# Moving the FFN ahead of the scores in each attention round

### Which function is being tuned?

```python
# x: (16, 4096, 1024) f32; all weights 1024 x 1024; LoRA rank 16
def attn(x):
    q, k, v = x @ Wq.T + bq, x @ Wk.T + bk, x @ Wv.T + bv
    scores = einsum('bqk,bsk->bqs', q, k) / sqrt(1024)
    masked = where(causal, abs(scores), -inf)       # scores * sign(scores)
    return softmax(masked) @ v @ Wo.T + bo
def ffn(x):
    return x @ int4(kernel) + bias + (x @ a) @ b    # int4: round to 16 levels
x = x + layernorm(attn(layernorm(x)))
x = x + layernorm(ffn(layernorm(x)))
```

### What was edited?

TensorE's round becomes: FFN of tile i-2, scores of tile i+1, values of tile i. VectorE's round becomes: sums of the values product, `xa_evac`, `attn_out`, `attn_out2`, then all of `ffn_out` of tile i-2, and only then the row maxima of tile i+1. Before, the row maxima stood ahead of `ffn_out`, with `xa_evac` placed inside them or ahead of them by the size of the tiles. ScalarE writes `h2` of tile i-1 behind the first two chunks of scores (and behind `finish_y`, which follows the second), not behind the first five.

```diff
@@ tensor_prog
             for i in range(NB):
+                if 0 <= i - 2 and i < NB - 2:
+                    ffn(t, i - 2)
                 if i + 1 < NB:
                     scores(t, i + 1)
-                if 0 <= i - 2 and i < NB - 2:
-                    ffn(t, i - 2)
                 if 0 <= i < NB:
                     values(t, i)
@@ vector_prog
             for i in range(NB):
-                first = i + 1 >= NB or BORD[i + 1][1] < 5
-                early = first or NCH[i + 1] <= (4 if BORD[i - 1][1] < 4 else 3)
                 here = i >= 2 and i < NB - 2
                 if 0 <= i - 1:
                     attn_stats(v, i - 1)
-                    if first and here:
+                    if here:
                         xa_evac(v, i - 2)
                     attn_out(v, i - 1)
-                    if early and not first and here:
-                        xa_evac(v, i - 2)
                     attn_out2(v, i - 1)
-                if i + 1 < NB:
-                    row_max(v, i + 1, i - 2 if here and not early else None)
                 if here:
                     ffn_out(v, i - 2)
+                if i + 1 < NB:
+                    row_max(v, i + 1)
@@ row_max
-        def row_max(v, i, xa):
+        def row_max(v, i):
             for c in range(NCH[i]):
                 wd = min(512, 128 * (tile + 1) - 512 * c)
-                if c == NCH[i] - (1 if NCH[i] > 5 else 2) and xa is not None:
-                    xa_evac(v, xa)
                 v.wait_ge(abs_d, CS[i] + c + 1)
@@ scalar_prog
                 if i + 1 < NB:
-                    for c in range(min(5, NCH[i + 1])):
+                    for c in range(min(2, NCH[i + 1])):
                         scores_abs(s, i + 1, c)
                         if c == min(2, NCH[i + 1]) - 1 and i >= 3:
                             finish_y(s, i - 3)
...
                 if 0 <= i + 1 < NB:
-                    for c in range(5, NCH[i + 1]):
+                    for c in range(2, NCH[i + 1]):
                         scores_abs(s, i + 1, c)
                     softmax(s, i + 1)
```

More of the change, by code:

```diff
@@ L748, in vector_a @@
             elif kind == "S":
-                row_max(v, a, None)
+                row_max(v, a)
             elif kind == "C" and a in ((1, 3) if c else (1, 3, 5, 7)):
```

### Where does the old version spend its time?

One profiled execution on the slowest core, in us unless ns is written; L12 is line 12 of the kernel. 1 busy time (PEld: TensorE's weight loads), 2 busy tenths in 40 slices (PEclk: granted clock), 3 DMA queues, 4 the chain that ended last, 5 costly groups with the idle time before them and its releaser, 6 DMA issues.

```text
span 1708.6 us, 27689 instructions; the slowest of 8 cores (1705.9 to 1708.6 us)
## 1 busy us (share of the span) xinstructions
PE 1688.3 (99%) x8555; PEld 786.4 (46%) x8555; DVE 991.9 (58%) x1840; ACT 655.7 (38%) x855; POOL 314.4 (18%) x950
## 2 busy tenths in 40 slices
PE   7999999999999999999999999999999999999998
PEld 3544444444444444444444444444444444444443
DVE  4777775555413455555565666676666665554555
ACT  3543333333213343433343434444443343433351
POOL 0431111111000111121212222222222212111112
PEclk9999999999999999999999999999999999999999
DMA  9888889795231344554455465677654445434332
GB/s 298 275 233 224 222 222 253 199 263 148 63 104 38 68 99 128 126 143 116 127 139 121 125 172 146 178 210 210 178 124 120 124 123 125 116 90 113 98 89 84
DMA packets 347378, 257.69 MB, mean 151 GB/s; under 512 B 271777, under 2 KB 304929, under 8 KB 343138
## 3 DMA queue, kind: packets, MB, share of 16 engines
q1 hardware_dynamic: 301298, 177.52, 43.3%
q10 hardware_dynamic: 45936, 78.40, 13.5%
HBM read 122.70 MB, written 67.11 MB: 111 GB/s over the span
## 4 chain that ended last, share of the span: by engine, by line
PE 96%; DMA 2%; DVE 1%; issue 0%; ACT 0%; SPq 0%; POOL 0%; ACTq 0%; DVEq 0%; POOLq 0%
PE S L556 27%; PE O L578 26%; PE F L610 12%; PE S L477 11%; PE F L513 6%; PE O L513 6%; PE F L614 2%; DMA wst<-wk 1%; PE F L578 1%; PE O L499 1%; PE F L499 1%; DMA g_scr<-Gst 1%; PE X L590 1%; PE O L360 0%; PE F L360 0%
## 5 line engine op out<-in xcount | busy, mean ns | idle before, releaser
L556 PE MATMUL S<-hT,Gq 128*128 128x512 bf16 (+3 forms) x2240 | 452.8, 361 | 0.0
L578 PE MATMUL O<-V,PT 128*128 128x512 bf16 x2048 | 452.3, 379 | 0.1
L1050 ACT ACTIVATE SA<-S,cq 128x512 f32<-128x512 f32 (+3 forms) x288 | 186.1, 651 | 507.6 <-PE S L556 485.1
L556 PEld LDWEIGHTS S<-hT,Gq 128*128 128x128 bf16 x2240 | 215.2, 98 | 237.5
L578 PEld LDWEIGHTS O<-V,PT 128*128 128x128 bf16 x2048 | 200.2, 98 | 242.1 <-issue 1.3
L477 PE MATMUL S<-hT,M 128*128 128x512 bf16 x1024 | 231.1, 379 | 0.6 <-ACT Gst L1021 0.5
L610 PE MATMUL F<-W,h2T 128*128 128x512 bf16 x976 | 220.4, 379 | 0.2 <-DVE xr L888 0.2
L828 DVE TENSOR_REDUCE st<-SA 128x1 f32<-128x512 f32 (+3 forms) x288 | 175.2, 634 | 65.1 <-ACT SA L1050 57.9
L1059 ACT ACTIVATE P<-SA,st 128x1280 bf16<-128x1280 f32 (+13 forms) x104 | 142.3, 1369 | 68.6 <-DVE st L837 65.7
L477 PEld LDWEIGHTS S<-hT,M 128*128 128x128 bf16 x1024 | 99.8, 98 | 120.7 <-issue 1.5
L997 ACT ACTIVATE h<-xr,stA 128x1024 bf16<-128x1024 f32 x56 | 69.4, 1240 | 219.1 <-DVE junk L763 207.9
(11 more groups left out here) (145 smaller groups left out, 1353.2 us busy)
## 6 DMA issues: line engine op xcount, KB each, us to landing
xr<-x SPq DMA_DIRECT2D x124, 512.0 KB, 4.6
y<-xr ACTq DMA_DIRECT2D x63, 512.0 KB, 2.6
Gq<-g_scr SPq DMA_DIRECT2D x63, 256.0 KB, 3.1
g_scr<-Gst ACTq DMA_DIRECT2D x60, 256.0 KB, 3.3
h_scr<-hT SPq DMA_DIRECT2D x8, 1024.0 KB, 8.0
v_scr<-V ACTq DMA_DIRECT2D x8, 1024.0 KB, 8.6
hT<-h_scr ACTq DMA_DIRECT2D x8, 1024.0 KB, 5.1
V<-v_scr ACTq DMA_DIRECT2D x8, 1024.0 KB, 5.0
```

Of the source, the lines that this page charges most:

```text
L556: mm = t.matmul(out=SR[(j + 2) % 3][:, 0:wd], lhsT=gq(i)[:, dc * 128:(dc + 1) * 128], rhs=hT[:, sl * 4096 + dc * 512:sl * 4096 + dc * 512 ...
L578: mm = t.matmul(out=values_pair(i)[:, hh * 512:(hh + 1) * 512], lhsT=PT[:, (i % 2) * 4096 + blk * 128:(i % 2) * 4096 + (blk + 1) * 128], r ...
L1050: s.activation(out=SA[:, c * 512:c * 512 + wd], in_=SR[(j + 2) % 3][:, 0:wd], func=AF.Abs, bias=cq[:, seq * 32 + tile:seq * 32 + tile + 1] ...
```

### How long did it take before?

| | before |
|---|---|
| time, median of 3 (lowest to highest) | 1710.63 us (1710.02 to 1711.58) |
| the profiled execution's own time | 1710.19 us |
| its span on the slowest core | 1708.6 us |
| TensorE busy | 1688.3 us (99%) |
| VectorE, ScalarE, GpSimd busy | 991.9, 655.7, 314.4 us |
| chain that ended last | TensorE 96%, DMA 2%, VectorE 1% |
| granted TensorE clock, mean | 0.999 |
| all waits of TensorE named in the trace | 11.2 us for ScalarE's weight casts at the start; 0.5 us and 0.2 us later |

### What was expected?

TensorE, 99% busy at full clock, was taken to bound the second phase, so the change could hardly gain. Late h2T (2.7 us) and late xaT (1.2 us) summed to 3.9 us lost: 1714.6 us, range 1710.3 to 1719.5.

### Faster or slower?

The kernel now needs 0.86% more time.

The changed kernel took 1725.82 us (median of 4, 1725.26 to 1726.55), against 1710.94 us for the kernel before on the same chip: 1.0086 times as long, 95% interval 1.0074 to 1.0099, or 14.9 us slower. The spans of the eight cores lie between 1718.2 and 1723.9 us (before: 1705.9 to 1708.6). Times are medians of all executions of a kernel; where in one of them the cores of a die ran at a lower clock, the ratio leaves it out, and it raises the median by 2.5 us for the kernel with ScalarE's part alone and by at most 0.5 us elsewhere.

A forecast was written before the change was run, and what follows sets the result against it.

The forecast's parts named there:

- h2T late in three rounds: FFNs of sequence 1's tiles 11, 10 and 17 wait for h2T, ready about 14.0 us after the values: 2.7 us.
- xaT late in two: At sequence 0's tiles 0 and 1, TensorE waits for xaT about 0.6 us each, 1.2 us together.
- the first term: Late h2T ahead of the FFN in three rounds of sequence 1: stalls of 0.7, 0.9 and 1.1 us, 2.7 us in all.
- its three terms: h2T's arrival after a tile's values: finish_y's end at 9.5 us, h2 1.2, transpose landing 3.0 after issue; about 14.0 us.
- the three waits that were foreseen: Waits for h2T in sequence 1 at tiles 11, 10 and 17 (followed by tile 0): 0.7, 0.9 and 1.1 us.
- After the first stall: Sequence 1's tile 10, following tile 11's stall, was given 13.1 us before its FFN against about 14.0 needed: 0.9 us.

### Why was the prediction wrong?

The prediction said 1714.6 us (1710.3 to 1719.5) by two losses: h2T late in three rounds, 2.7 us, and xaT late in two, 1.2 us. The measured time is 1725.8 us. The direction and the mechanism were right; the step that failed is the first term, sized at 2.7 us in three FFNs and measured at 9.2 us in seven, and a further loss of 3.4 us behind it, the clock's, was put at nothing.

**The main cause.** With the FFN ahead of the scores, the FFN of a tile has one scores less between the tile's values and itself. Its input h2T is ready 10.7 us after the round's scores began, if these have 8 key blocks or more: 6.0 us until ScalarE starts h2, 1.4 until the transpose is issued, 3.3 until the first matmul. TensorE bridges that time only where scores and values together have 25 key blocks or more (0.427 us each). Seven FFNs of the slowest core waited 9.2 us in all, where the kernel before had no such wait: five with 19 to 23 blocks, 7.3 us, on every core alike, and two with 25 blocks, 1.9 us, whose transposes landed late. Moving h2 back behind five chunks of scores, with all else as changed, made it 36.8 us in 19 waits and 1761.6 us, at the rounds where the block count puts them. Going back to the old order in eight of the 64 rounds took 9.2 us of waiting for h2T down to 0.8, but made a new wait of 3.2 us at the border, so the time fell to 1723.0 us only; in nine rounds, with that wait at 1.3 us, the kernel took 1719.6 us. Ten waits, two of them for h2T, account for the 8.5 us that were left on its slowest core. VectorE's new order was not run alone; in the changed kernel TensorE's waits for VectorE past the start are the 0.7 us for xaT.

**h2's start.** The prediction put h2 behind finish_y's end, 5.4 us after the scores began. The trace after has 6.0: the issue of the store of y stands between the two in ScalarE's program, 0.6 us. The row of finish_y alone doesn't show that; the row of the DMA issue behind it does. From the transpose's issue to the matmul it was 3.3 us and not 3.0, and from h2's start to that issue 1.4 and not 1.2. So h2T was usable 14.8 us after the values (4.1 for the FFN and 10.7), where the prediction said about 14.0 (its three terms add up to 13.7). Its figures for TensorE's work in these rounds were also 0.2 to 0.3 us above 4.1 us and 0.427 us a block. Together these 1.0 us lengthened the three waits that were foreseen and made waits of 0.8 and 0.6 us in the two rounds of 23 blocks, which had been taken as safe. The 1.4 and 0.4 us in two rounds of 25 blocks came from transposes that were at the matmul 5.0 and 4.3 us after their issue; the prediction took the median for all.

**"After the first stall."** The prediction let the first wait give time to the next tile, that of tile 10. It does not: h2 is held by the chunks of scores ahead of it, and these start behind the FFN that waited. The chain begins anew with each round's scores, so each short round pays in full: the FFNs of tiles 11 and 10 of sequence 1 waited 1.7 and 2.3 us, where 0.7 and 0.9 were forecast, and that of tile 17 waited 1.9, where it was 1.1: 6.0 us and not 2.7 in the three rounds that were foreseen.

**The clock.** The prediction priced a wait by its length. On the slowest core the FFNs behind waits of 2.3 and 1.9 us ran at a granted clock of about 0.6 of 2.4 GHz, the mean of a stretch that is partly at 1.2 GHz, and took 5.30 us and not 3.61: 3.4 us more. Of the seven other cores, with the same two idle times, one lost the clock at both places, three at one and three at none. With 1.7 us of matmuls of no use put in front of the three longest waits, no FFN on any core ran slow, the 976 FFN matmuls were busy 220.4 us again and not 223.8, and the kernel took 1723.3 us. The Trainium skill, "TensorE: Matmul & The Clock Gate", section "What's actually happening", has it that "the default state is throttled, and activity releases the throttle", with the two levels 1.2 and 2.4 GHz; the profile agrees, 1.00 in the stretch ahead of the FFN, 0.58 behind the idle time, 1.00 in the next stretch.

**xaT, and the last scores.** xaT was forecast at 0.6 us in each of two FFNs. They waited 0.3 and 0.4 us in the trace, 0.5 and 0.6 with the overlap of two matmuls, at the forecast places. That is close, but not earned by the working: xaT needed after 4.2 and 4.6 us and ready after 4.6 gives 0.4 us and nothing. The 0.9 us that the last scores wait for the absolute value of their third chunk wasn't seen: that round has no FFN, so h2 comes 7.7 us after the scores began and stands ahead of that chunk now.

**ScalarE's part is harmless only together with TensorE's.** With h2 behind two chunks alone in the old order the kernel took 1762 to 1768 us, as the third chunk's absolute value then waits for h2 and the scores for their bank (29.5 us in 23 waits). With the new order of TensorE and VectorE and without ScalarE's part, 1761.6 us. Together, 1725.8 us. The two parts each undo most of what the other breaks.

**DMA traffic.** It is a small part of what made the changed kernel slow: on the slowest core its transposes of h2 landed after 3.1 us in the median, as before (3.0), and 4.8 at most (4.9), but two late ones now cost the 1.9 us named above. And it holds back a repair. Starting h2 1.7 us sooner, by putting finish_y behind it, gave 1726.6 us, no gain: the waits past the reloads nearly vanished, but the store of y was now issued 1 us into the transpose's own issue. On each of the eight cores some transpose then took 2.8 to 3.4 us to issue, where the longest of the changed kernel took 2.0 to 2.7, and the last to land took 6.7 to 8.8 us, where it had been 4.7 to 5.6. With finish_y and its store behind the first chunk, so that the store and the reload left together just ahead of the transpose, it was 6.7 us to the matmul and 1740.4 us; with the reload issued first again, 4.1 us and 1727.9 us. The Trainium skill, "DMA: Bandwidth & Descriptors", section "Queues, rings and completion order", states that the queues of SyncE and ScalarE lie on the same 16 DMA engines, each of which takes turns between them packet by packet. The later landings beside a store and a reload fit that, but no run here shows the turns themselves. What stretches single transposes, the store's issue, its data or the other cores' traffic, was not taken apart.

### What carries over to other kernels?

Where a pipeline step is moved earlier, don't sum average slack: write the arrival of its input as a fixed time from an event of the round, count the work that lies between in every round, and take the shortest rounds; include the DMA issues that stand in the producer's program. A wait is priced with what the clock does behind it, on the core that has it worst. And moving a producer forward may put its DMA beside a bulk transfer: compare the landing times, not only the starts.

### What did the runs show of the hardware?

- Idle times of 1.9 and 2.3 us on TensorE were followed by an FFN partly at half the clock on five of eight cores (16 matmuls in 5.05 to 5.30 us and not 3.61) and by none on three with the same waits.
- A DMA transpose of 128x1024 bf16, which lands in 3.0 us in the median, took 6.7 us to its reader behind 1.5 MB issued 2.4 to 2.9 us ahead of it. With a store of 0.5 MB issued on ScalarE's queue 1 us into its own issue, this took 1.2 us in most rounds and 2.5 to 3.2 us in six of 64 on the core read.
- A store's issue of 0.34 us on ScalarE's queue kept the next activation back by 0.57 us.
